# A fifth pair of output-weight blocks in seven products, joined weight sums, and one last store

## The chip, the cores and the metric

The kernel runs on the 8 cores of one Trainium2 chip, each with 256 of the 2048 rows and all of the weights; the cores do not talk to each other. The metric is the device time in microseconds of the slowest core.

## The reference

All arrays are fp32. For x of 2048 x 1024 and six weight matrices of 1024 x 1024 (`out_w` is 3072 x 1024):

```python
linear_out = x @ linear_w + linear_b
deep_out = silu(x @ deep1_w + deep1_b)
deep_out = silu(deep_out @ deep2_w + deep2_b)
cross_term = x * (x @ cross_w.T) + cross_b
cross_out = cross_term @ proj_w + proj_b
combined = concatenate([linear_out, deep_out, cross_out])
combined = (combined - bn_mean) * rsqrt(bn_var + BN_EPS) * bn_gamma + bn_beta
out = silu(combined @ out_w + out_b)
out = layernorm(out) * ln_gamma + ln_beta
```

## The kernel before

Every fp32 operand is split into a rounded high part (fp32r, made by ScalarE, ACT: a copy) and the remainder (made by VectorE, DVE: a subtraction), and a product is three matmuls on TensorE (PE): high x high, high x low, low x high. All orders are written out by hand, one in-order program per engine, joined by semaphores.

**Chunks.** The weights arrive as a stream of chunks c of 128 x 1024 fp32 (512 KB), loaded by the SyncE queue (SP) into six raw slots (`w_raw`, `RAW`), then split into six split buffers (`w_split`, `SPLIT`). Load c waits until the last split that reads slot c - 6 is done (`last_split_of`, line 354), and loads go out in order. ACT splits c (line 560) when it has landed, when PE has used chunk c - 6, and, for weight sums, when DVE has formed them. DVE then forms the low part (line 675), and PE starts on the chunk.

**Tiles.** Chunks 0 to 39 are the five layers deep1, cross, deep2, proj and linear, eight tiles t each. Around them ACT and DVE also turn each tile into activations: for tile t DVE does the tile's scaling (line 737), the low part of tile t - 1 (line 766), and the split of chunk t + 5. `x_split`, the split input, is read last by the linear tiles.

**Output product.** The combined activations (24 blocks q of 128: deep2 0 to 7, proj 8 to 15, linear 16 to 23) times `out_w`, for two row tiles of 128 and 1024 output columns in two halves of 512. A whole block costs PE 12 matmuls of 512 columns (line 463 to 468). For the deep2 blocks a Strassen-like scheme pairs block j with block j + 4: the 2 x 2 products (rows by columns) are done as seven products of 512 columns (lines 480 to 482, 21 matmuls instead of 24), which collect in seven banks of PSUM. It needs four sums of activations per pair (`sum_blocks`, done for all pairs at once) and four of weights (`sum_weights`, lines 687 to 692). A pair takes four steps of `z_chunks`: "left" (the two blocks' left halves), "corner" (a right half, after which DVE forms the weight sums in place), "T1T3" and "T2T4" (the sums, split like any chunk). Order before: four times a pair and two wholes (c40 to c63), then eight wholes (c64 to c71).

**Last six blocks.** The last `TAIL` = 6 blocks are done piece by piece of the output, so that the first pieces are finished (bias, silu, layer norm) while PE works on the later ones. Before PE begins them it waits for `products_done`: DVE must have read the products out of PSUM and combined them with the bias (`form_bases`, lines 771 to 790). In DVE's program `form_bases` stands behind the split of chunk `last_product` + 6, where `last_product` is the last pair's T2T4 chunk (c61; so behind c67), and it waits until PE has used that chunk.

**The end.** The last row tile is scaled and stored in three pieces, of 512, 256 and 256 columns (`finish`, line 861; the store is line 368).

## Time and profile before

| | |
|---|---|
| median of three runs | 191.45 us (lowest 191.2) |
| the profiled execution | 191.59 us |
| its span, slowest core | 189.8 us (cores 188.5 to 189.8) |
| granted TensorE clock, mean of a core | 0.987 to 0.995 |
| busy: PE, DVE, ACT | 181.3, 154.6, 119.0 us |
| bytes moved by DMA | 37.48 MB |

Times in the rows are microseconds from the span's start. A timeline row gives the start, the length of the group, the engine and line, and how many operations were merged (x6). Operations of one engine overlap by a little, so the cost of one in a row of them is the distance from its start to the next start, not its own length.

### The profile page before, as it was taken

How to read it: one execution, taken by the hardware profiler on the slowest of the kernel's cores; microseconds unless marked ns; L12 is line 12 of the kernel's file. 1: busy time of each engine (PE TensorE's matmuls, PEld its weight loads, DVE VectorE, ACT ScalarE, POOL GpSimd, SP SyncE). 2: the span in 40 equal slices, each digit the busy share in tenths (PEclk: the TensorE clock that was granted, in tenths of full speed). 3: DMA queues.
4: the chain of work that ended last, by engine and by line, in shares of the span. 5: the costliest groups of instructions: out<-in, count | busy, mean ns of one | idle time of the engine just before them, and what ended most of it. 6: DMA issues, size and time to landing. Idle time of an engine off the chain costs nothing.

```text
span 189.8 us, 2744 instructions; the slowest of 8 cores (188.5 to 189.8 us)
## 1 busy us (share of the span) xinstructions
PE 181.3 (96%) x962; PEld 157.0 (83%) x962; DVE 154.6 (81%) x239; ACT 119.0 (63%) x202; POOL 13.5 (7%) x24
## 2 busy tenths in 40 slices
PE   7899999999999999999999999999999999999950
PEld 7788888888888888888888888888888888888850
DVE  1285859769999877879998989999999878983684
ACT  4375659879899667589785786739384664421120
POOL 0000239610000000000000000000000000000310
PEclk9999999999999999999999999999999999999997
DMA  3999999999998775566667970084878599200033
GB/s 33 278 300 279 312 309 319 310 245 231 339 268 217 239 197 157 194 183 167 211 220 161 251 253 1 7 275 164 208 234 231 212 253 299 117 0 0 0 114 111
DMA packets 14910, 37.48 MB, mean 197 GB/s; under 512 B 1440, under 2 KB 5024, under 8 KB 14896
## 3 DMA queue, kind: packets, MB, share of 16 engines
q1 hardware_dynamic: 14432, 35.66, 63.8%
q0 software_dynamic: 464, 1.64, 3.8%
q8 instruction: 8, 0.13, 0.3%
q14 instruction: 6, 0.05, 0.1%
HBM read 36.25 MB, written 1.05 MB: 196 GB/s over the span
## 4 chain that ended last, share of the span: by engine, by line
PE 91%; DMA 3%; DVE 1%; SPq 1%; ACT 1%; DVEq 0%; issue 0%
PE bank L445 31%; PE bank L449 16%; PE bank L468 8%; PE bank L465 8%; PE bank L463 8%; PE bank L376 7%; PE bank L381 4%; PE bank L481 3%; PE bank L482 3%; PE bank L480 3%; DMA w_raw<-stream 3%; DVE bank L852 0%; DVEq L142 0%; SPq L351 0%; SPq L332 0%
## 5 line engine op out<-in xcount | busy, mean ns | idle before, releaser
L675 DVE TENSOR_TENSOR w_split<-w_raw,w_split 128x1024 fp32r<-128x1024 f32 x64 | 74.9, 1188 | 10.5 <-ACT w_split L560 10.1
L560 ACT ACTIVATE w_split<-w_raw 128x1024 fp32r<-128x1024 f32 x64 | 64.6, 1024 | 21.6 <-DMA w_raw<-stream 6.3
L445 PE MATMUL bank<-x_split,w_split 128*128 128x512 f32 x128 | 32.1, 392 | 0.0
L445 PEld LDWEIGHTS bank<-x_split,w_split 128*128 128x128 f32 x128 | 23.1, 189 | 4.2
L376 PE MATMUL bank<-x_split,w_split 128*128 128x512 f32 x64 | 19.1, 398 | 0.8 <-ACT w_split L547 0.8
L449 PEld LDWEIGHTS bank<-x_split,w_split 128*128 128x128 f32 x128 | 17.5, 191 | 1.2
L449 PE MATMUL bank<-x_split,w_split 128*128 128x256 f32 x128 | 17.9, 283 | 0.0
L666 DVE TENSOR_TENSOR w_split<-w_raw,w_split 128x512 fp32r<-128x512 f32 (+1 forms) x17 | 11.1, 660 | 7.5 <-ACT w_split L547 7.1
L445 PE MATMUL bank<-cross_split,w_split 128*128 128x512 f32 x64 | 16.0, 393 | 0.0
L445 PE MATMUL bank<-h_split,w_split 128*128 128x512 f32 x64 | 16.0, 393 | 0.0
L547 ACT ACTIVATE w_split<-w_raw 128x512 fp32r<-128x512 f32 (+1 forms) x17 | 10.2, 607 | 8.2 <-DMA w_raw<-stream 7.7
L465 PE MATMUL bank<-w_split,h_split 128*128 128x512 f32 (+1 forms) x38 | 13.5, 356 | 0.0
L463 PE MATMUL bank<-w_split,h_split 128*128 128x512 f32 (+1 forms) x38 | 13.5, 356 | 0.0
L376 PEld LDWEIGHTS bank<-x_split,w_split 128*128 128x128 f32 x64 | 11.1, 188 | 2.8 <-ACT w_split L547 1.2
L445 PEld LDWEIGHTS bank<-cross_split,w_split 128*128 128x128 f32 x64 | 11.5, 189 | 2.0
L445 PEld LDWEIGHTS bank<-h_split,w_split 128*128 128x128 f32 x64 | 11.5, 189 | 2.0
L468 PE MATMUL bank<-w_split,h_split 128*128 128x512 f32 (+1 forms) x38 | 12.9, 356 | 0.0
L594 ACT ACTIVATE lows<-bank,shift,scale 128x256 f32<-128x256 f32 x16 | 8.9, 558 | 5.9 <-PE bank L449 5.9
L463 PE MATMUL bank<-w_split,proj_norm 128*128 128x512 f32 x32 | 12.5, 389 | 0.0
L465 PE MATMUL bank<-w_split,proj_norm 128*128 128x512 f32 x32 | 12.5, 389 | 0.0
L381 PE MATMUL bank<-x_split,w_split 128*128 128x256 f32 x64 | 12.1, 281 | 0.0
L732 DVE TENSOR_TENSOR totals<-bank,lows 128x256 f32<-128x256 f32 x24 | 10.1, 419 | 2.1 <-ACT lows L589 2.1
(92 smaller groups left out, 284.3 us busy)
## 6 DMA issues: line engine op xcount, KB each, us to landing
w_raw<-stream SPq DMA_DIRECT2D x56, 512.0 KB, 6.4
w_raw<-stream SPq DMA_DIRECT2D x15, 256.0 KB, 8.3
x_raw<-x_t SPq DMA_DIRECT2D x8, 128.0 KB, 7.0
out<-y SPq DMA_DIRECT2D x3, 256.0 KB, 2.1
out_bias<-rows POOLq DMA_DIRECT2D x1, 512.0 KB, 7.6
ln_gamma<-rows POOLq DMA_DIRECT2D x1, 512.0 KB, 9.8
ln_beta<-rows POOLq DMA_DIRECT2D x1, 512.0 KB, 12.3
w_raw<-stream SPq DMA_DIRECT2D x2, 128.0 KB, 5.6
```

The costliest lines, as they stand in the source:

```text
L376: return nc.tensor.matmul(bank[:, b, :], w, act[:, k, :, :].rearrange("p h r -> p (h r)"), start=k == 0, stop=k == K - 1)
L381: return nc.tensor.matmul(bank[:, b, 0:R], w, act[:, k, 0, :], start=False, stop=False)
L445: nc.tensor.matmul(bank[:, t % BANKS, :], hi[:, k, :], source[layer][:, k, :, :].rearrange("p h r -> p (h r)"), start=k == 0, stop=False)
L449: last = nc.tensor.matmul(bank[:, t % BANKS, 0:R], lo[:, k, :], source[layer][:, k, 0, :], start=False, stop=k == K - 1)
L463: nc.tensor.matmul(z_out(p), hi, w_hi_part[:, p[1]:p[2]], start=start, stop=False, skip_group_check=joins)
L465: nc.tensor.matmul(z_out(p), hi, w_lo_part[:, p[1]:p[2]], start=False, stop=False, skip_group_check=joins)
L468: last = nc.tensor.matmul(z_out(p), lo, w_hi_part[:, p[1]:p[2]], start=False, stop=q in stops or p is WHOLE and q == tail - 1, skip_group_ ...
L547: nc.scalar.activation(lead(w_split[:, :, 0, :], i), lead(w_raw, i), ACT.Copy).then_inc(w_hi, 1)
L560: nc.scalar.activation(w_split[:, c % SPLIT, 0, at], w_raw[:, raw % RAW, at], ACT.Copy).then_inc(w_hi, 1)
L666: nc.vector.tensor_tensor(lead(w_split[:, :, 1, :], i), lead(w_raw, i), lead(w_split[:, :, 0, :], i).bitcast(F32), ALU.subtract).then_inc( ...
L675: nc.vector.tensor_tensor(w_split[:, c % SPLIT, 1, at], w_raw[:, raw % RAW, at], w_split[:, c % SPLIT, 0, at].bitcast(F32), ALU.subtract). ...
L732: nc.vector.tensor_tensor(total, part, low, ALU.add).then_inc(total_ready, 1)
```

## The change

Five things, in the code's order:

1. The order of the output product becomes `Z_ORDER`: pair, whole, whole, then three times pair, whole, then a pair of proj's blocks 8 and 12 (the fifth; c61 to c64), three wholes (c65 to c67) and the last six (c68 to c73). There are 74 chunks instead of 72; the bytes loaded are the same. `last_product` is now c64.
2. A pair is loaded as two plain chunks (block j, block j + 4): "B11" splits half of the first (512), "B2" all of the second (1024). The first two weight sums go, as one operation of 1024 columns, into a new buffer `t13`, where the second's slot is above the first's; else as two of 512.
3. proj's values are kept in `y` instead of a ring of four; after tile 34 DVE forms four sums of 128 columns of them, and behind c47 ACT and DVE split these into `x_split`.
4. `form_bases` has two operations of 1024, two of 512 and one of 512, instead of seven of 512, and stands behind `last_product` + 5 (c69).
5. The last two pieces are scaled by one operation and stored by one DMA.

```diff
-PAIRS = K // 2
+PAIRS = tuple(range(K // 2)) + (K,)
+Z_ORDER = "PWWPWPWPWPWWW" + "W" * TAIL
...
-STORES = ((0, 0, 512), (0, 512, 1024)) + tuple(p[:3] for p in Z_PIECES if p[0] == 1)
+STORES = ((0, 0, 512), (0, 512, 1024), (1, 0, 512), (1, 512, 1024))
...
-            def products(part, j, c):
-                if part == "left":
-                    product("P1", j, c, deep_norm, j, 0, 0)
-                    return product("P2", j, c, deep_norm, j + K // 2, 0, 1)
-                if part == "corner":
-                    return product("P3", j, c, sums_split, j + K // 2, 0, 1)
+            def products(part, q, c):
+                act, sums, k = dest[NORMED[q // K]], sums_split[q // K], q % K
+                if part == "B11":
+                    return product("P1", q, c, act, k, 0, 0)
+                if part == "B2":
+                    product("P2", q, c, act, k + K // 2, 0, 0)
+                    return product("P3", q, c, sums, k + K // 2, 0, 1)
...
+            def split_proj_sums_hi():
+
+                wait_tile(act, TILES - 1)
+                act.wait_ge(s2_summed, 4)
+                for to, of in zip(blocks_of(x_split[:, :, 0, :]), blocks_of(proj_vals)):
+                    nc.scalar.activation(to, of, ACT.Copy).then_inc(s2_hi, 1)
...
                 dve.wait_ge(w_ready, split_count(c))
-                nc.vector.tensor_tensor(b22, b22, b12, ALU.subtract).then_inc(w_summed, 1)
-                nc.vector.tensor_tensor(b12, b12, b11, ALU.subtract).then_inc(w_summed, 1)
-                dve.wait_ge(w_summed, 4 * j + 2)
-                nc.vector.tensor_tensor(b11, b22, b11, ALU.add).then_inc(w_summed, 1)
-                dve.wait_ge(w_summed, 4 * j + 3)
-                nc.vector.tensor_tensor(b21, b21, b11, ALU.subtract).then_inc(w_summed, 1)
+                if second > first:
+                    nc.vector.tensor_tensor(t13[:, :].rearrange("p (a n) -> p a n", a=2), w_raw[:, first:second + 1, N:D],
+                                            w_raw[:, first, :].rearrange("p (a n) -> p a n", a=2),
+                                            ALU.subtract).then_inc(w_summed, 1)
+                else:
+                    nc.vector.tensor_tensor(t13[:, 0:N], b12, b11, ALU.subtract)
+                    nc.vector.tensor_tensor(t13[:, N:D], b22, b12, ALU.subtract).then_inc(w_summed, 1)
+                done = sums_before(c)
+                dve.wait_ge(w_summed, done + 1)
+                nc.vector.tensor_tensor(b11, t13[:, N:D], b11, ALU.add).then_inc(w_summed, 1)
+                dve.wait_ge(w_summed, done + 2)
+                nc.vector.tensor_tensor(b12, b21, b11, ALU.subtract).then_inc(w_summed, 1)
...
+            def sum_proj_blocks():
+
+                (a11, a12), (a21, a22) = (blocks_of(proj_vals[:, :, r:r + P]) for r in (0, P))
+                dve.wait_ge(act_ready, 4 * K)
+                nc.vector.tensor_tensor(a22, a21, a22, ALU.add).then_inc(s2_summed, 1)
...
-                base_step(c11, p1, out_bias[:, 0:N])
-                base_step(c21, p6, c11)
+                base_step(c1, p1[:, None, :].to_broadcast([P, 2, N]), bias)
+                base_step(c2, p6[:, None, :].to_broadcast([P, 2, N]), c1)
+
+                base_step(c12, p5, c22)
                 base_step(c21, p7, c21)
-                base_step(c12, p1, out_bias[:, N:D])
-                base_step(c12, p6, c12)
-                base_step(c12, p5, c12)
                 nc.vector.tensor_tensor(c22, p7, c12, ALU.add).then_inc(products_done, 1)
...
+            BASES_BESIDE = last_product + SPLIT - 1
             for c in range(TILES + AHEAD, CHUNKS):
                 split_lo(c)
-                if c == last_product + SPLIT:
+                if c == TILES + AHEAD + 2 and PAIRS[-1] >= K:
+                    split_proj_sums_lo()
+                if c == BASES_BESIDE:
                     wait_chunk_used(dve, last_product)
...
-            for i in (2, 3, 4):
+            for i in (2, 3):
                 finish(i)
```

What this moves is seen in DVE's program at three places. The first is the second pair (c46 to c49 in both kernels): the splits `w_split<-w_raw`, and the sums in `w_raw`. Before:

```order
L675 TENSOR_TENSOR w_split<-w_raw,w_split 128x1024 x2
L675 TENSOR_TENSOR w_split<-w_raw,w_split 128x512
L687 TENSOR_TENSOR w_raw<-w_raw 128x512
L688 TENSOR_TENSOR w_raw<-w_raw 128x512
L690 TENSOR_TENSOR w_raw<-w_raw 128x512
L692 TENSOR_TENSOR w_raw<-w_raw 128x512
L675 TENSOR_TENSOR w_split<-w_raw,w_split 128x1024 x5
```

After, from c45 to c51 (`t` is `t13`, and `x_split<-y` are the two remainders of proj's sums):

```order
L704 TENSOR_TENSOR w_split<-w_raw,w_split 128x1024
L704 TENSOR_TENSOR w_split<-w_raw,w_split 128x512
L704 TENSOR_TENSOR w_split<-w_raw,w_split 128x1024
L716 TENSOR_TENSOR t<-w_raw 128x1024
L724 TENSOR_TENSOR w_raw<-t,w_raw 128x512
L726 TENSOR_TENSOR w_raw<-w_raw 128x512
L761 TENSOR_TENSOR x_split<-y,x_split 128x256 x2
L704 TENSOR_TENSOR w_split<-t,w_split 128x1024
L704 TENSOR_TENSOR w_split<-w_raw,w_split 128x1024 x2
L704 TENSOR_TENSOR w_split<-w_raw,w_split 128x512
```

The half split moved ahead of the full one, one sum of 1024 stands for two of 512, and only one whole follows before the next pair's B11.

The second place is the fifth pair, from its B2 (c62), and the bases (`spare`), in the program after:

```order
L704 TENSOR_TENSOR w_split<-w_raw,w_split 128x1024
L720 TENSOR_TENSOR t<-w_raw 128x512
L721 TENSOR_TENSOR t<-w_raw 128x512
L724 TENSOR_TENSOR w_raw<-t,w_raw 128x512
L726 TENSOR_TENSOR w_raw<-w_raw 128x512
L704 TENSOR_TENSOR w_split<-t,w_split 128x1024
L704 TENSOR_TENSOR w_split<-w_raw,w_split 128x1024 x6
L823 TENSOR_TENSOR spare<-bank,out_bias 128x1024
L823 TENSOR_TENSOR spare<-bank,spare 128x1024
L823 TENSOR_TENSOR spare<-bank,spare 128x512 x2
L842 TENSOR_TENSOR spare<-bank,spare 128x512
L704 TENSOR_TENSOR w_split<-w_raw,w_split 128x1024 x4
```

Before, the fourth pair's last split and the bases stood so (the eight splits are c60 to c67):

```order
L675 TENSOR_TENSOR w_split<-w_raw,w_split 128x1024 x8
L771 TENSOR_TENSOR spare<-bank,out_bias 128x512
L771 TENSOR_TENSOR spare<-bank,spare 128x512 x2
L771 TENSOR_TENSOR spare<-bank,out_bias 128x512
L771 TENSOR_TENSOR spare<-bank,spare 128x512 x2
L790 TENSOR_TENSOR spare<-bank,spare 128x512
L675 TENSOR_TENSOR w_split<-w_raw,w_split 128x1024 x4
```

In both, four splits are left behind the bases. Ahead of them stand six splits after the last pair's final one (c62 to c67) in the kernel before, and five (c65 to c69) in the one after.

## Rows read from the trace of the kernel before

**Rows 1.** The page, part 1: busy us (share of the span) of each engine.

```profile
PE 181.3 (96%) x962; PEld 157.0 (83%) x962; DVE 154.6 (81%) x239; ACT 119.0 (63%) x202; POOL 13.5 (7%) x24
```

**Rows 2.** The page, part 4: the chain that ended last, by engine.

```profile
PE 91%; DMA 3%; DVE 1%; SPq 1%; ACT 1%; DVEq 0%; issue 0%
```

**Rows 3.** Windows: length, then PE, PEld, DVE, ACT, POOL busy (count), PEclk, DMA share, GB/s.

```profile
125.00:130.00 5.00, 5.00 (x24) 4.14 (x23) 4.90 (x7) 1.58 (x2) 0.00 (x0) 1.00 0.91 276
...
165.00:170.00 5.00, 5.00 (x26) 4.25 (x25) 4.96 (x7) 1.06 (x1) 0.00 (x0) 1.00 0.00 0
```

**Rows 4.** Timeline, PE: start us, us, engine, line, operation, operands.

```profile
120.12 0.40 PE L480 MATMUL bank<-w_split,deep_norm 128*128 128x512 f32 x1
...
166.39 0.28 PE L463 MATMUL bank<-w_split,h_split 128*128 128x256 f32 x1
...
182.84 0.28 PE L468 MATMUL bank<-w_split,h_split 128*128 128x256 f32 x1
```

**Rows 5.** Timeline, DVE, last tiles; in brackets: idle before, and its releaser.

```profile
111.01 1.23 DVE L675 TENSOR_TENSOR w_split<-w_raw,w_split 128x1024 fp32r<-128x1024 f32 x1 [0.44 <-ACT w_split L560]
...
112.15 1.22 DVE L714 TENSOR_TENSOR cross_split<-x_raw,cross_split 128x1024 fp32r<-128x1024 f32 x1
113.28 0.48 DVE L737 SCALAR_TENSOR_TENSOR vals<-bank,scale,lows 128x256 f32<-128x256 f32 x1
...
114.01 0.69 DVE L675 TENSOR_TENSOR w_split<-w_raw,w_split 128x512 fp32r<-128x512 f32 x1
```

**Rows 6.** Timeline, DVE, output product.

```profile
122.18 1.23 DVE L675 TENSOR_TENSOR w_split<-w_raw,w_split 128x1024 fp32r<-128x1024 f32 x1 [0.25 <-ACT w_split L560]
...
126.65 0.69 DVE L687 TENSOR_TENSOR w_raw<-w_raw 128x512 f32<-128x512 f32 x1
127.26 0.69 DVE L688 TENSOR_TENSOR w_raw<-w_raw 128x512 f32<-128x512 f32 x1
127.98 0.69 DVE L690 TENSOR_TENSOR w_raw<-w_raw 128x512 f32<-128x512 f32 x1
...
129.31 6.50 DVE L675 TENSOR_TENSOR w_split<-w_raw,w_split 128x1024 fp32r<-128x1024 f32 x6
...
156.94 2.51 DVE L675 TENSOR_TENSOR w_split<-w_raw,w_split 128x1024 fp32r<-128x1024 f32 x2 [1.11 <-ACT w_split L560]
159.37 0.68 DVE L771 TENSOR_TENSOR spare<-bank,out_bias 128x512 f32<-128x512 f32 x1
...
164.32 4.65 DVE L675 TENSOR_TENSOR w_split<-w_raw,w_split 128x1024 fp32r<-128x1024 f32 x4
```

**Rows 7.** Timeline, ACT, output product.

```profile
129.48 4.42 ACT L560 ACTIVATE w_split<-w_raw 128x1024 fp32r<-128x1024 f32 x5 [0.39 <-DVE w_raw L692]
...
155.84 1.06 ACT L560 ACTIVATE w_split<-w_raw 128x1024 fp32r<-128x1024 f32 x1 [1.46 <-DMA w_raw<-stream]
```

**Rows 8.** Line 357: landing of loads issued at 121.2, 131.8, 150.3; of all from 95.

```profile
DMA to landing us min/median/max: 4.4/4.4/4.4
...
DMA to landing us min/median/max: 4.9/4.9/4.9
...
L357 SPq DMA_DIRECT2D w_raw<-stream x1: 328/328/328, 150.3 to 150.3; - x1
...
DMA to landing us min/median/max: 5.5/5.5/5.5
...
DMA to landing us min/median/max: 4.4/7.3/9.0
```

**Rows 9.** Timeline, DVE, the end; groups by shape, line 861; windows, the last us.

```profile
185.65 1.52 DVE L861 SCALAR_TENSOR_TENSOR y<-bank,rstd,ln_beta 128x512 f32<-128x512 f32 x3
...
L861 DVE SCALAR_TENSOR_TENSOR y<-bank,rstd,ln_beta 128x512 f32<-128x512 f32 x1 | 0.7, 742 | 0.0
...
187.00:187.50 0.50, 0.00 (x0) 0.00 (x0) 0.18 (x1) 0.00 (x0) 0.00 (x0) 1.00 0.47 176
187.50:188.00 0.50, 0.00 (x0) 0.00 (x0) 0.00 (x0) 0.00 (x0) 0.00 (x0) 0.66 1.03 379
```

More of the change, by code:

```diff
@@ L45 @@
 PARAMS = 17 * K
-PAIRS = K // 2
+PAIRS = tuple(range(K // 2)) + (K,)
 PRODUCT_BANK = {"P1": 0, "P2": 1, "P3": 2, "P5": 3, "P7": 4, "P6": 5, "P4": 6}
+Z_ORDER = "PWWPWPWPWPWWW" + "W" * TAIL
 def z_chunks():
-    raw, others = 0, list(range(K, 3 * K))
-    for j in range(PAIRS):
-        for part, of in (("left", raw), ("corner", raw + 1), ("T1T3", raw + 1), ("T2T4", raw)):
-            yield part, j, of
-        raw += 2
-        for _ in range(2):
+    raw, pairs = 0, list(PAIRS)
+    others = [q for q in range(3 * K) if q not in PAIRS and q - K // 2 not in PAIRS]
+    for kind in Z_ORDER:
+        if kind == "P":
+            q = pairs.pop(0)
+            for part, of in (("B11", raw), ("B2", raw + 1), ("T1T3", raw + 1), ("T2T4", raw)):
+                yield part, q, of
+            raw += 2
+        else:
             yield "whole", others.pop(0), raw
             raw += 1
-    for q in others:
-        yield "whole", q, raw
-        raw += 1
 Z_CHUNKS = tuple(z_chunks())
-Z_RAWS = tuple((part, at) for part, at, _ in Z_CHUNKS if part in ("left", "corner", "whole"))
+FIRST_WHOLE = next(q for part, q, _ in Z_CHUNKS if part == "whole")
+Z_RAWS = tuple(q for kind, q, _ in Z_CHUNKS if kind == "whole" or kind == "B11"
+               for q in ((q,) if kind == "whole" else (q, q + K // 2)))
 CHUNKS = TILES + len(Z_CHUNKS)
@@ L135, in chunk_columns @@
 def chunk_columns(c):
-    return slice(D // 2, D) if part_of(c) == "corner" else slice(0, D)
+    return slice(0, D // 2) if part_of(c) == "B11" else slice(0, D)
 def rec_tower(nc, x_t, stream, params, rows, out):
@@ L296, in value_of, with sums_before, raw_view, blocks_of @@
             layer, m = layer_of(t)
-            return deep_vals[:, m, :] if layer == "deep2" else vals[:, t % RING, :]
+            if layer in ("deep2", "proj"):
+                return (deep_vals if layer == "deep2" else proj_vals)[:, m, :]
+            return vals[:, t % RING, :]
+        def sums_before(c):
+            return 3 * PAIRS.index(Z_CHUNKS[c - TILES][1])
+        def raw_view(c):
+            return t13 if part_of(c) == "T1T3" else w_raw[:, raw_of(c) % RAW, :]
+        def blocks_of(tensor):
+            n = sum(q >= K for q in PAIRS)
+            return [tensor[:, at:at + n] for at in (0, K // 2)]
         def wait_bank_read(eng, t):
@@ L354, in _ @@
                 sp.wait_ge(w_ready, split_count(last_split_of(c - RAW)))
[L355 to L364 removed]
+                sp.dma_start(w_raw[:, c % RAW, :], stream[c if c < TILES else TILES + Z_RAWS[c - TILES]]).then_inc(
+                    w_loaded[c % RAW], 16)
             for i, (r, lo, hi) in enumerate(STORES):
@@ L461, in z_step @@
                 for p in pieces:
-                    start = starts or p is WHOLE and q == K
+                    start = starts or p is WHOLE and q == FIRST_WHOLE
                     nc.tensor.matmul(z_out(p), hi, w_hi_part[:, p[1]:p[2]], start=start, stop=False,
@@ L471, in z_step, with product @@
                 return last
-            def product(name, j, c, act, k, r, half):
+            def product(name, q, c, act, k, r, half):
                 b = PRODUCT_BANK[name]
@@ L678, in split_lo @@
                     sum_weights(c)
             def sum_weights(c):
-                j = Z_CHUNKS[c - TILES][1]
-                first, second = (w_raw[:, raw_of(i) % RAW, :] for i in (c - 1, c))
-                b11, b21 = first[:, 0:N], first[:, N:D]
-                b12, b22 = second[:, 0:N], second[:, N:D]
+                first, second = (raw_of(i) % RAW for i in (c - 1, c))
+                b11, b12 = w_raw[:, first, 0:N], w_raw[:, first, N:D]
+                b21, b22 = w_raw[:, second, 0:N], w_raw[:, second, N:D]
@@ L835, in piece_stats, with store_parts @@
                     nc.vector.bn_stats(stats[:, r, at // Q, :], part).then_inc(stats_ready, 1)
+            def store_parts(i):
+                r, lo, hi = STORES[i]
+                to, gamma, beta = y[:, r, lo:hi], ln_gamma[:, lo:hi], ln_beta[:, lo:hi]
+                if i < 3:
+                    return z_out(Z_PIECES[2]) if r else to, to, gamma, beta
+                b, n = Z_PIECES[3][3], (hi - lo) // 2
+                return (bank[:, b:b + 2, 0:n],) + tuple(a.rearrange("p (b n) -> p b n", b=2) for a in (to, gamma, beta))
             def centre(r):
@@ L844, in centre @@
                 if r:
[L845 to L848 removed]
+                    parts = [(store_parts(i)[0], store_parts(i)[2]) for i in (2, 3)]
                 else:
```

91 lines of the change are left out of this document (51 added, 40 removed).

## The prediction

> **What bounds the kernel now.** I read the page's busy times first: the reader is to see that TensorE (PE) is busy 96% of the span and VectorE (DVE) 81% [rows 1]. The chain that ended last is 91% PE [rows 2]. The windows then show the output product (from 120 us on) with PE busy 5.00 of 5 us at the granted clock 1.00, and DVE at 4.90 and 4.96 of the same 5 us [rows 3]. So PE sets the time, but DVE is close behind, and a change that gives work from PE to DVE has to be costed on both. The PE rows give PE's rate: its first product matmul starts at 120.12, the first of the last six K-blocks at 166.39 [rows 4]. Between them stand 4 pairs of 21 matmuls and 10 whole blocks of 12, 204 in all: 46.27/204 = 0.2268 us each, with no gap.
>
> **PE's gain.** The fifth pair does with 21 matmuls what two whole blocks did with 24. With 5 x 21 + 8 x 12 = 201 matmuls the last six blocks could begin at 120.12 + 201 x 0.2268 = 165.71: 0.68 us earlier. Nothing else on PE is removed.
>
> **DVE's prices.** Start to start, a 1024 split costs 1.13 (112.15 to 113.28); the two tile steps of 256 that follow cost 0.73 (113.28 to 114.01), 0.40 and 0.33 [rows 5]. A 512 operation costs 0.61 (126.65 to 127.26), and 0.72 where the next must wait for its result (127.26 to 127.98), so such a wait is 0.11; the four sums of a pair cost 2.66 (126.65 to 129.31) [rows 6]. The new joined sum of 1024 is not in the trace; below it cannot cost less than the 1024 split at 1.13, above not more than the two sums it replaces, 0.61 + 0.72 = 1.33. I take 1.13 + 0.11 = 1.24, as it has the split's size, type and operand count. Sums then cost 1.24 + 0.72 + 0.61 = 2.57. But pairs three and five have their second buffer below their first (slots 5 and 0), so they keep two operations and 2.66. The edit saves 0.09 for three pairs: next to nothing.
> The second half of a pair is two splits, 2.26, and 0.12 more: ScalarE (ACT) starts the T2T4 split at 129.48, after the last sum, and needs 1.06 [rows 7]. A pair is then 0.61 (B11) + 1.24 (B2 and a wait) + 2.57 or 2.66 + 2.38 = 6.80 or 6.89.
>
> **DVE against PE.** Before, a pair and two wholes cost DVE 6.89 + 2.26 = 9.15 against PE's 45 x 0.2268 = 10.21: DVE gains 1.06 per round. After, the second to fourth rounds hold one whole: 7.93 to 8.02 against 33 x 0.2268 = 7.48. DVE loses about 0.5 a round.
> Up to c44 (the first whole block) little shifts. Added are the four proj sums of 128 columns, not in the trace: half of a 256's 0.33 plus the wait 0.11 is the floor, 0.28, a 256 with its wait, 0.44, the ceiling; I take 0.31, nearer the floor, because the size is half, and 1.15 for four (1.0 to 1.7). The first block's 512 saves 0.52, the second's 1024 adds 0.52 less 0.09. That is 1.1, and the cover is DVE's idle time at 111.01 (0.44 of it, and what follows is late by less) and at 122.18 (0.25), both waits for ACT [rows 5, 6]. Walking the rows with these prices, the proj sums and the smaller split bring DVE to 113.2 instead of 113.28, the larger block and its sums to 117.7 instead of 114.01 + 0.72 + 2.66 = 117.4, and c44 to 122.2, where it starts at 122.18 now. Upper end: 0.5 later.
> From there: c44, the last tile's 0.33 and c45 end at 122.2 + 1.13 + 0.33 + 1.13 = 124.8. Pair two with the two proj remainders of 256 (2 x 0.33, which hide the 0.12): 7.34, to 132.1. Whole 133.3, pair three 140.2, whole 141.3, pair four 148.1, whole 149.2, pair five 156.1; its last split itself ends at 156.2. PE wants that split (c64) after 159 matmuls, at 120.12 + 36.06 = 156.2, and the one before it (c63) 1.36 earlier at 154.8, where DVE ends at 154.9. So PE waits 0.1 to 0.2 there, but DVE's lead is used up. Before, DVE ended the same place (the issue at 150.3 follows it [rows 8]) 3.9 us ahead of PE: 166.39 less 54 matmuls is 154.1.
>
> **The bases, where I see the loss.** PE may not begin the last six blocks before form_bases has read the products and written the bases. Now: bases from 159.37 to about 164.4 (the split after it starts at 164.32), 2.0 us before PE asks at 166.39 [rows 6, 4]. After: PE ends c64 at 157.7, has three wholes (8.16) instead of four, and asks at 165.85. form_bases stands behind the split of c69. That block's raw buffer is the one of B11 of the fifth pair, so its load is issued only when c64 is split, at 156.2. The first load of such a burst landed after 4.4, 4.9 and 5.5 us, all loads after 4.4 to 9.0 [rows 8]. I take 5.1, between the last two, since loads just ahead of it still move, as at 150.3. Landed at 161.3; ACT starts at once (150.3 + 5.5 = 155.8, started 155.84) and DVE 1.10 later (156.94) [rows 7, 6]; so 162.45, and form_bases at 163.6. Its operations: two of 1024 with a wait, 2 x 1.24 (ceiling: the four of 512 at 0.72 that they stand for, 2.88; floor 2.26), two of 512 with a wait 1.44, the last 0.69: 4.6 for 4.95 now. PE goes on at 168.2, after a stall of 2.35. Against 166.39 that is 1.8 later, the 0.68 already in it.
> Then DVE splits c70 to c73 from 168.1 and ends at 172.7; PE wants c73 after six matmuls of half the columns (0.68) and 15 of 0.2268, at 172.3: 0.4 more. Now DVE has 1.6 to spare there.
> **The end.** The last two pieces are finished in one operation: now 512, 256, 256 take 1.52 from 185.65; after, 512's 0.64 start to start and one of 512 at 0.74: 0.14 less, and the last store goes out that much earlier [rows 9].
> **Sum.** 1.8 + 0.4 - 0.15 = 2.05 on the profiled execution's 191.59 (its span is 189.8, 1.8 lie around it; the runs' median 191.45 is 0.1% lower): 193.6, which I round to 193.7.
>
> **A rule weighed.** The rows give 4.4 to 5.5 us for the first load of a burst [rows 8]. The Trainium skill ("DMA: Bandwidth & Descriptors", section "Anatomy of one DMA") fits a transfer, on the GpSimd path, with 2.0 us plus its bytes over 436 GB/s; an estimate from it for 512 KB is 3.2 us. By that the stall would be 1.9 shorter and the time about 191.8; no load of this trace was that quick, so the rows decide.
>
> **Rivals.** *Not slower: no stall before the last six blocks.* If c69's load comes early enough, or DVE keeps some lead, by 2.35 us together, PE goes on at 165.85; what then counts is the shorter PE work, 191.59 - 0.68 + 0.15 - 0.15 = 190.9. For it: DVE's prices are tight rows, and small waits that I counted may vanish. Against: the quickest landing saves 0.7 and the floors of the unknown operations another 0.6. It decides from 2.35 on; anything between gives 191 to 193.
> *DVE falls further behind.* At the ceilings (proj sums 0.5 later, joined operations 0.1 each, landing at 6.2, halfway to the 7.3 of all loads) the stall is over 4 us: 195.5. Against: no row asks for all of that together.
> *The clock falls in the gap.* PE would stand for over 2 us in front of 16.7 us of matmuls (166.39 to 183.1). In the rows PE's last matmul starts at 182.84, and the clock is still 1.00 at 187.5, then falls to the lower level, 1.2 GHz [rows 4, 9]. Matmuls at that level would take twice as long: from nothing to 16.7 more. I take 2, for 4 us of work done in that state: 195.7. The Trainium skill ("TensorE: Matmul & The Clock Gate", section "HAM oscillation") has a long enough gap between matmuls put the clock back to its low level; the end of this trace agrees, behind a longer rest than I expect here.
>
> **Chances.** Forecast (a stall of 1.5 to 3.3 us, 192.8 to 194.7) 0.66; no or a small stall (190.7 to 192.8) 0.20; DVE further behind 0.08; clock 0.06. A measurement of this kernel tells 2% from no change, here 187.6 and 195.3. Faster has only what I can't think of, 0.01; slower the last two cases at most, 0.13; within 2% 0.86. The range runs from the no-stall case, 190.7, to 195.4.
>
> **What would show it.** In the profile after: PE's idle time in front of the first matmul of the last six blocks, about 2.3 us, released by DVE's last base operation (right), or none (wrong); form_bases starting after a wait of DVE for ACT and of ACT for a w_raw load; DVE's end of c64 at 156 and PE's start of c64 right behind; 201 matmuls in between; 1024 sums at 1.2; the last finishing operation at 0.74. If c64 is split by 153 or the load lands within 3 us, the prediction is wrong.

## The result and the profile after

The changed kernel takes 195.48 us (median; 194.95 to 196.14), the kernel before, timed beside it, 191.45 (191.20 to 191.82). The ratio is 1.022, with a 95% interval of 1.0195 to 1.0241: the loss is clear of noise, though the interval still reaches the border of 2%. The forecast was 193.7 and "within 2%", and the time lies just above its range, which ends at 195.4. The profiled execution took 195.08 us, with a span of 193.2 on its slowest core, core 6. All rows below are of that core where no other is named. Executions in a second, slower state, in which some cores have a lower granted clock than the others, are left out of all comparisons, which leaves eight of the runs below without one.

The page of the kernel after, part 1, beside [rows 1], and part 4, beside [rows 2]:

```profile
PE 181.2 (94%) x959; PEld 156.2 (81%) x959; DVE 159.5 (83%) x245; ACT 121.2 (63%) x206; POOL 13.3 (7%) x24
...
PE 76%; DVE 11%; DMA 6%; ACT 3%; issue 1%; SPq 1%; DVEq 0%; ACTq 0%
```

PE is busy as long as before (181.3), although it does less: there is a stretch in which it works more slowly. The chain that ended last, 91% PE before, now runs through DVE and a DMA as well. Its steps, in order of time (start, length, what), show where it leaves PE:

```profile
154.52 1.24 DVE w_split L704
...
155.77 5.65 DMA w_raw<-stream
...
161.44 1.07 ACT w_split L580
...
162.67 1.01 issue
163.68 1.23 DVE spare L823
```

DVE's split of c64 (154.52) frees the slot, the load into it takes 5.65, ACT and DVE split c69, and then `form_bases` begins. DVE's timeline, beside [rows 6]; in brackets the idle time before and its releaser:

```profile
154.52 5.77 DVE L704 TENSOR_TENSOR w_split<-w_raw,w_split 128x1024 fp32r<-128x1024 f32 x5
162.54 1.23 DVE L704 TENSOR_TENSOR w_split<-w_raw,w_split 128x1024 fp32r<-128x1024 f32 x1 [2.25 <-ACT w_split L580]
163.68 1.22 DVE L823 TENSOR_TENSOR spare<-bank,out_bias 128x1024 f32<-128x1024 f32 x1
164.93 2.67 DVE L823 TENSOR_TENSOR spare<-bank,spare 128x1024 f32<-128x1024 f32 x3
167.64 0.69 DVE L842 TENSOR_TENSOR spare<-bank,spare 128x512 f32<-128x512 f32 x1
168.25 4.62 DVE L704 TENSOR_TENSOR w_split<-w_raw,w_split 128x1024 fp32r<-128x1024 f32 x4
```

ACT's timeline, beside [rows 7], names what it waits for, a load:

```profile
161.44 1.06 ACT L580 ACTIVATE w_split<-w_raw 128x1024 fp32r<-128x1024 f32 x1 [3.16 <-DMA w_raw<-stream]
```

And PE's, beside [rows 4]: the first product matmul, the last one ahead of the last six blocks, and what follows:

```profile
119.44 0.40 PE L499 MATMUL bank<-w_split,deep_norm 128*128 128x512 f32 x1
...
165.13 0.61 PE L487 MATMUL bank<-w_split,h_split 128*128 128x512 f32 x2
168.38 0.58 PE L482 MATMUL bank<-w_split,h_split 128*128 128x256 f32 x1 [2.64 <-DVE spare L842]
...
169.84 0.63 PE L482 MATMUL bank<-w_split,h_split 128*128 128x512 f32 x1
170.26 0.63 PE L484 MATMUL bank<-w_split,h_split 128*128 128x512 f32 x1
...
171.51 0.40 PE L484 MATMUL bank<-w_split,h_split 128*128 128x512 f32 x1
171.74 0.39 PE L487 MATMUL bank<-w_split,h_split 128*128 128x512 f32 x1
...
186.32 0.28 PE L487 MATMUL bank<-w_split,h_split 128*128 128x256 f32 x1
```

PE stands for 2.64 us in front of the last six blocks, released by the last base operation (`spare`, L842). Behind the gap a 512 takes 0.42 to 0.43 from start to start, and from 171.51 on 0.23 again. The windows (columns as in [rows 3]; the clock is the number behind POOL's) say why:

```profile
125.00:130.00 5.00, 5.00 (x24) 4.14 (x23) 4.90 (x7) 2.29 (x3) 0.00 (x0) 1.00 0.92 288
165.00:170.00 5.00, 2.36 (x11) 1.90 (x10) 4.90 (x6) 3.18 (x3) 0.00 (x0) 0.80 0.32 129
167.00:168.00 1.00, 0.00 (x0) 0.00 (x0) 0.97 (x2) 0.81 (x1) 0.00 (x0) 1.00 0.05 20
168.00:169.00 1.00, 0.61 (x3) 0.62 (x4) 1.00 (x2) 0.95 (x1) 0.00 (x0) 0.52 0.00 0
169.00:170.00 1.00, 1.00 (x6) 1.00 (x6) 1.00 (x2) 0.11 (x1) 0.00 (x0) 0.50 0.00 0
170.00:171.00 1.00, 1.00 (x4) 0.81 (x3) 1.00 (x2) 0.00 (x0) 0.00 (x0) 0.50 0.00 0
171.00:172.00 1.00, 1.00 (x5) 0.75 (x5) 1.00 (x2) 0.00 (x0) 0.00 (x0) 0.77 0.00 0
```

The granted clock is still 1.00 from 167 to 168, with no matmul at all, and stands at 0.50, the lower of TensorE's two levels (1.2 of 2.4 GHz), from about 168 to 171.5. So PE pays for the gap twice: once by waiting, and once by 3 us of work at half speed.

This differs by core. The same places of all eight cores, where z is a core's first product matmul (119.44 above; 118.9 to 120.1 before). In the kernel before every core stood at z + 46.27 for the first of the last six blocks, and needed 16.73 from there to the end of its last matmul.

| core | bases begin | gap, us | last six begin | clock 164 to 172 | last six take | span |
|---|---|---|---|---|---|---|
| 5 | z + 42.83 | 1.28 | z + 47.54 | 1.00 | 17.25 | 190.1 |
| 3 | z + 43.02 | 1.47 | z + 47.72 | 1.00 | 17.26 | 190.6 |
| 0 | z + 43.09 | 1.54 | z + 47.80 | 1.00 | 17.25 | 190.6 |
| 7 | z + 43.20 | 1.63 | z + 47.91 | 1.00 | 17.27 | 190.5 |
| 2 | z + 43.86 | 2.33 | z + 48.56 | 1.00 | 17.27 | 191.6 |
| 4 | z + 44.20 | 2.65 | z + 48.91 | 0.80 | 18.44 | 192.9 |
| 1 | z + 44.23 | 2.68 | z + 48.93 | 0.79 | 18.41 | 193.0 |
| 6 | z + 44.24 | 2.64 | z + 48.94 | 0.79 | 18.22 | 193.2 |

Every core has the gap, by as much as its load of c69 is late. Three have the fallen clock too, and these end last. Core 2, with a gap of 2.33 (2.35 forecast) and its clock kept, has a span of 191.6, close to the 191.9 of the forecast (189.8 + 2.05); the metric takes core 6.

### The profile page after: what moved, and what is told of

It reads as the page before. It is cut to its first block, busy times and chain, and to the rows that moved or that the text cites. A ratio compares the mean times of both kernels' runs of the same rounds, so it can differ in the third digit from the quotient of the medians.

```text
span 193.2 us, 2756 instructions; the slowest of 8 cores (190.1 to 193.2 us)
## 1 busy us (share of the span) xinstructions
PE 181.2 (94%) x959; PEld 156.2 (81%) x959; DVE 159.5 (83%) x245; ACT 121.2 (63%) x206; POOL 13.3 (7%) x24
## 4 chain that ended last, share of the span: by engine, by line
PE 76%; DVE 11%; DMA 6%; ACT 3%; issue 1%; SPq 1%; DVEq 0%; ACTq 0%
PE bank L464 30%; PE bank L468 16%; PE bank L395 7%; DMA w_raw<-stream 6%; DVE w_split L704 5%; PE bank L482 5%; PE bank L487 4%; PE bank L484 4%; PE bank L400 4%; ACT w_split L580 2%; DVE spare L823 2%; PE bank L499 2%; PE bank L501 2%; PE bank L500 2%; DVE w_raw L724 1%
## 5 line engine op out<-in xcount | busy, mean ns | idle before, releaser
L704 DVE TENSOR_TENSOR w_split<-w_raw,w_split 128x1024 fp32r<-128x1024 f32 (+1 forms) x61 | 70.4, 1178 | 9.2 <-ACT w_split L580 8.8
L580 ACT ACTIVATE w_split<-w_raw 128x1024 fp32r<-128x1024 f32 (+1 forms) x61 | 60.5, 1015 | 8.4 <-DMA w_raw<-stream 6.9
L468 PE MATMUL bank<-x_split,w_split 128*128 128x256 f32 x128 | 17.8, 282 | 0.0
L482 PE MATMUL bank<-w_split,h_split 128*128 128x512 f32 (+1 forms) x38 | 14.3, 377 | 2.6 <-DVE spare L842 2.6
L484 PE MATMUL bank<-w_split,h_split 128*128 128x512 f32 (+1 forms) x38 | 14.0, 369 | 0.0
L580 ACT ACTIVATE w_split<-t 128x1024 fp32r<-128x1024 f32 x5 | 5.3, 1062 | 13.2 <-issue 9.6
L487 PE MATMUL bank<-w_split,h_split 128*128 128x512 f32 (+1 forms) x38 | 13.4, 369 | 0.0
L987 POOL TENSOR_TENSOR rstd<-mv,ln_eps 128x1 f32<-128x1 f32 x2 | 1.4, 706 | 148.2 <-DVE mv L908 148.2
```

Source lines behind the costliest of these rows:

```text
L468: last = nc.tensor.matmul(bank[:, t % BANKS, 0:R], lo[:, k, :], source[layer][:, k, 0, :], start=False, stop=k == K - 1)
L482: nc.tensor.matmul(z_out(p), hi, w_hi_part[:, p[1]:p[2]], start=start, stop=False, skip_group_check=joins)
L484: nc.tensor.matmul(z_out(p), hi, w_lo_part[:, p[1]:p[2]], start=False, stop=False, skip_group_check=joins)
L487: last = nc.tensor.matmul(z_out(p), lo, w_hi_part[:, p[1]:p[2]], start=False, stop=q in stops or p is WHOLE and q == tail - 1, skip_group_ ...
L580: nc.scalar.activation(w_split[:, c % SPLIT, 0, at], raw_view(c)[:, at], ACT.Copy).then_inc(w_hi, 1)
L704: nc.vector.tensor_tensor(w_split[:, c % SPLIT, 1, at], raw_view(c)[:, at], w_split[:, c % SPLIT, 0, at].bitcast(F32), ALU.subtract).then_ ...
```

## The experiments

The theory is the forecast's: DVE's lead is used up, so c69's load is issued late, and the bases behind its split hold PE up; now with a second half, the clock that falls in the gap. Rivals are that other parts of the change cost the time, and that the clock costs nothing, because a core that is late ends last anyway. Ratios are to the kernel before on the same chip, with 95% intervals.

### The change without the fifth pair

```diff
-PAIRS = tuple(range(K // 2)) + (K,)
-Z_ORDER = "PWWPWPWPWPWWW" + "W" * TAIL
+PAIRS = tuple(range(K // 2))
+Z_ORDER = "PWWPWWPWWPWWWW" + "W" * TAIL
```

> The kernel after without its fifth pair: four pairs, two whole blocks between and six behind the last two pairs' wholes as in the kernel before, but with the joined weight sums, the plain loads, the shorter form_bases behind the fifth split after the last pair, and the one last store. Theory (the fifth pair's work on VectorE and the order around it are the loss; the small edits are worth 0.15 us): 191.3 us (190.9 to 191.8), no gap before the last six blocks. Rival (the joined sums, their extra buffer or the new loads cost time): over 193.

Measured: 191.27, ratio 0.9985 (0.996 to 1.001). All cores begin the last six at z + 46.27 without a gap, as before. The parts that are left (joined sums, bases in fewer operations, the last store) cost nothing that shows; the loss comes with the fifth pair, the order it brings and its sums of proj's values, which this kernel leaves out as well.

### The bases one split earlier, and one later

```diff
-            BASES_BESIDE = last_product + SPLIT - 1
+            BASES_BESIDE = last_product + SPLIT - 2
```

> The kernel after, with form_bases one chunk earlier in VectorE's program (behind the split of c68, whose load was issued long before, instead of c69). Theory (the loss is the wait of form_bases for c69's load, and the TensorE clock that falls in that gap): form_bases starts at about 160.2 instead of 163.7, TensorE's gap of 2.6 us in front of the last six blocks is gone, 0.75 us come back as a wait for c73's split, no core's clock falls; 192.0 us (191.5 to 192.6). Rival (VectorE's work alone is the bound, wherever the bases stand): the same gap reappears before c69 to c73, 194 us or more.

Measured: 192.2, ratio 1.004 (1.002 to 1.007). c68's load does not wait for c64, so nothing stands between c68's split and the bases. DVE, core 0 (z = 118.86):

```profile
153.94 5.77 DVE L704 TENSOR_TENSOR w_split<-w_raw,w_split 128x1024 fp32r<-128x1024 f32 x5
159.62 1.22 DVE L823 TENSOR_TENSOR spare<-bank,out_bias 128x1024 f32<-128x1024 f32 x1
...
164.19 5.76 DVE L704 TENSOR_TENSOR w_split<-w_raw,w_split 128x1024 fp32r<-128x1024 f32 x5
```

The bases begin at z + 40.76 on all cores, and PE goes on at z + 46.10 without a gap, at clock 1.00. One number in the code takes the ratio from 1.022 to 1.004. It doesn't make the change pay: PE begins the last six 0.17 earlier than before, not 0.68 (201 matmuls without a wait would end at z + 45.59), since 0.43 goes in one wait at z + 35.1 for the split of the fifth pair's T1T3 chunk, c63, counted from start to start; and the last six take 17.8 instead of 16.73, because DVE, with five splits left behind the bases, hands over c71 to c73 late.

The other way, `last_product + SPLIT`, puts the bases behind c70:

> The kernel after, with form_bases one chunk later (behind c70, the second load that waits for the fifth pair). Theory (the bases wait for a load): c70's load lands about 2.0 us later than c69's (ScalarE starts it at 163.4 instead of 161.4), the gap grows to about 4.6 us on the slowest cores, the clock falls on nearly all cores; 197.5 us (196.5 to 199). Rival (VectorE's work is the bound): 195.5 as after.

Measured: 198.39, ratio 1.038 (1.030 to 1.045). The gaps are 2.64 to 4.99 us, and the clock fell on seven of the eight cores. PE of core 4, with the longest gap, and of core 1, the one whose clock stayed:

```profile
170.82 0.58 PE L482 MATMUL bank<-w_split,h_split 128*128 128x256 f32 x1 [4.99 <-DVE spare L842]
171.20 0.42 PE L484 MATMUL bank<-w_split,h_split 128*128 128x256 f32 x1
```

```profile
168.60 0.39 PE L482 MATMUL bank<-w_split,h_split 128*128 128x256 f32 x1 [3.44 <-DVE spare L842]
168.83 0.28 PE L484 MATMUL bank<-w_split,h_split 128*128 128x256 f32 x1
```

Core 1 needs 16.84 for the last six, the others 18.1 to 19.45. So the place of the bases is the cause, one step each way: 192.2, 195.5, 198.4.

### A seventh raw slot

```diff
-RAW = 6
+RAW = 7
```

(To make room, `ln_beta` lies on `totals` and is loaded later; the split buffers stay six.)

> The kernel after with seven raw slots instead of six (ln_beta, loaded later, takes the place of a buffer that is free by then): c69's load then follows the split of c60 instead of c64; the bases stand where they stood, behind c69. Theory (the gap is the wait of the bases for c69's load, which the slot holds back): VectorE goes from c68 to c69 without a wait, the bases start at about z+41.9 instead of z+43 to z+44.2 (z is a core's first product matmul), the gap is 0.5 us or less, no clock falls; what stays is VectorE's own lateness, about 1 us: 192.0 us (191.4 to 192.7). Rival (the slot has nothing to do with it; VectorE alone): 195.5 as after.

Measured: 192.2, ratio 1.006 (1.003 to 1.008). In DVE's program only the sums of pairs three and five change: with seven slots they are joined too, and c64's split starts 0.14 earlier. The main thing is that c69's load no longer waits for c64. DVE and PE of core 0 (z = 119.01; cores 1 to 3, 6 and 7 agree to 0.04):

```profile
153.94 6.90 DVE L704 TENSOR_TENSOR w_split<-w_raw,w_split 128x1024 fp32r<-128x1024 f32 x6
160.76 1.22 DVE L823 TENSOR_TENSOR spare<-bank,out_bias 128x1024 f32<-128x1024 f32 x1
```

```profile
165.47 0.39 PE L482 MATMUL bank<-w_split,h_split 128*128 128x256 f32 x1 [0.34 <-DVE spare L842]
```

Six splits in a row without a wait, bases at z + 41.75, a gap of 0.3, the clock at 1.00. This shows the chain: slot, load, split of c69, bases. DVE's own work, which hardly changed, is not what makes the gap. With the load early, the remaining loss is the gap of 0.3 and 17.26 for the last six, 0.53 more than before: the wait for c73.

### What the fallen clock costs

Ten matmuls by a zero weight keep PE at work in the gap (the lines that make the tile `zeros` at the start are left out here):

```diff
+            pe.wait_ge(zeros_ready, 1)
+            for _ in range(10):
+                nc.tensor.matmul(bank[:, 1, :], zeros[:, :], lin_norm[:, 0, :, :].rearrange("p h r -> p (h r)"),
+                                 start=False, stop=False, skip_group_check=True)
```

> The kernel after, with ten matmuls of a zero weight tile (512 columns each, 2.27 us in all, they add zeros to a bank that is still collecting) in front of the wait for the bases. The gap stays, but TensorE is busy in it. Theory (part of the loss is the clock that falls in the gap on some cores): the matmul after the gap starts when it did, the clock stays 1.00 on every core, the slowest core's last matmuls at 0.43 us each are gone; 1.5 to 1.9 us less than after, 193.7 us (193.2 to 194.2). Rival (the clock is no part of it): 195.5 as after.

Measured: 195.42, ratio 1.022 (1.015 to 1.030); the 193.7 expected of it missed. The clock was kept, on all eight cores of the profile, and the time was not lower. The loads landed later in this profile than in the one above, with bases at z + 44.85 to 45.33 on cores 0, 2 and 6, where the latest above was z + 44.24. To weigh the clock alone, a core with an equally late load is needed. The changed kernel was run again:

> The kernel after, beside the filled one on the same chip: 195.5 us. Theory (the slowest core is one with a late load and a fallen clock): the slowest cores of the profile are those with a gap of 2.6 us or more and matmuls of 0.43 us behind it.

Measured: 196.4 (194.8 to 197.0), ratio 1.025 (1.020 to 1.031), and its profile (the second profile, below) has such cores: without any filling, the bases begin at z + 44.8 to 45.1 on four of them, so the filling isn't what makes a load late. Core 2 with the filling (bases z + 45.33) and core 4 without (z + 45.13), PE:

```profile
165.51 2.50 PE L546 MATMUL bank<-h_split,zeros 128*128 128x512 f32 x10
169.41 0.39 PE L484 MATMUL bank<-w_split,h_split 128*128 128x256 f32 x1 [1.41 <-DVE spare L849]
```

```profile
169.00 0.39 PE L482 MATMUL bank<-w_split,h_split 128*128 128x256 f32 x1 [3.55 <-DVE spare L842]
```

and their windows, the filled one first:

```profile
170.00:172.00 2.00, 2.00 (x12) 1.70 (x11) 2.00 (x3) 0.00 (x0) 0.00 (x0) 1.00 0.00 0
```

```profile
170.00:172.00 2.00, 2.00 (x6) 1.59 (x6) 2.00 (x3) 0.00 (x0) 0.00 (x0) 0.52 0.00 0
```

Twelve matmuls against six in two microseconds. The filled core's last matmul ends at z + 67.28, the other's at z + 68.30, from bases that began 0.2 earlier. Around z + 44.8 it is z + 66.8 (filled, cores 0 and 6) against z + 68.0 and z + 69.2 (cores 7 and 0 of the second profile). That core 0, in windows:

```profile
168.00:170.00 2.00, 1.02 (x5) 1.03 (x5) 1.97 (x4) 1.17 (x2) 0.00 (x0) 0.57 0.00 0
170.00:172.00 2.00, 2.00 (x7) 1.71 (x7) 2.00 (x3) 0.00 (x0) 0.00 (x0) 0.50 0.00 0
172.00:174.00 2.00, 2.00 (x6) 1.52 (x6) 2.00 (x3) 0.00 (x0) 0.00 (x0) 0.50 0.00 0
174.00:176.00 2.00, 2.00 (x8) 1.57 (x7) 0.82 (x3) 0.00 (x0) 0.00 (x0) 0.72 0.00 0
```

The clock is at 0.50 there for nearly 7 us. All cores of the three profiles can be weighed in the same way, by the time from the first base operation to the last matmul. It is 21.95 to 21.98 us on the eleven cores that had a gap left and kept their clock, filled or not, and 22.84 to 24.38 on the nine where the clock fell. So the fall costs a core with an equal load 0.9 to 2.4 us. An estimate of its share of the kernel's time: with that taken off each core, the slowest span would be 192.2 instead of 193.2 in the first profile, and 192.8 instead of 195.1 in the second; the rest of the loss stays without it.

How often the clock falls is seen in the nine executions of the changed kernel that have spans and clocks by core: 34 of 72 cores have a mean granted clock below 0.985, which no core of the kernel before nor of the two kernels above without a gap has; their median span is 193.1, that of the other 38 is 190.8, and the slowest core was one of the 34 in all nine. With the filling it is 1 of 40 cores, the slowest of its execution. A lower time with the filling was not shown, though: the slowest span averages 194.0 over these nine and 193.8 over the five with the filling, whose loads were not the same. That a late load alone can bring a core to 193.5 is shown by the filled core 0.

### The same kernel where TensorE is slower

One more pair of runs came to a chip on which every core, in either kernel, was granted a mean clock of about 0.89 (some windows 0.81), so that their times stand only beside each other.

> The changed kernel itself, beside the other on the same chip: 195.6 (the nine executions so far give 194.8 to 197.0), a mean clock under 0.985 on about half of the cores, the slowest core among these.

Measured: 203.84 against 204.51 for the kernel before, ratio 0.997 (0.9945 to 1.0001). The expectation, made for the usual clock, doesn't fit, but the profile bears on the theory from another side. The loads are as late as ever; DVE and PE of core 7 (z = 128.19):

```profile
170.70 1.22 DVE L704 TENSOR_TENSOR w_split<-w_raw,w_split 128x1024 fp32r<-128x1024 f32 x1 [1.71 <-ACT w_split L580]
171.84 1.22 DVE L823 TENSOR_TENSOR spare<-bank,out_bias 128x1024 f32<-128x1024 f32 x1
...
176.41 4.62 DVE L704 TENSOR_TENSOR w_split<-w_raw,w_split 128x1024 fp32r<-128x1024 f32 x4
```

```profile
177.78 0.62 PE L487 MATMUL bank<-w_split,h_split 128*128 128x512 f32 x2
178.23 0.28 PE L482 MATMUL bank<-w_split,h_split 128*128 128x256 f32 x1
```

The bases still begin at z + 42.3 to 44.8 over the cores, but PE needs to z + 49.5 to 50.1 for its 201 matmuls, and no core has a gap. Without the gap the loss is gone. A gain is not shown, as the interval reaches 1.0001; the three matmuls that the fifth pair saves would be worth 0.4% here (3 x 0.25 us, an estimate from 201 matmuls in 50 us).

Two kernels with filling matmuls ran beside it, the first with six for the ten above, the second with fourteen and the bases behind c70:

```diff
-            for _ in range(10):
+            for _ in range(6):
```

> The changed kernel with six matmuls of 512 columns by a zero weight (6 x 0.2268 = 1.36 us) put in PE's program ahead of the wait for the bases; they add nothing to the products. The shortest gap seen behind the fifth pair was 1.26 us, so nearly all of it lies in idle time on every core. If the fallen clock is worth what the rows say (1.0 us and more in the last six blocks of a core where it falls): the mean granted clock is 0.985 or more on nearly every core, the slowest core's span is 0.8 us below that of the changed kernel, and the time is 194.8, with the rest of the loss (3 us) left to the late load. If the clock is worth nothing because a late core is slow anyway: the clock comes back and the time stays within 0.2 of the changed kernel's.

```diff
-            for _ in range(10):
+            for _ in range(14):
...
-            BASES_BESIDE = last_product + SPLIT - 1
+            BASES_BESIDE = last_product + SPLIT
```

> The bases behind the split of c70, where the gaps were 2.6 to 5.0 us and the clock fell on nearly every core, with fourteen matmuls by a zero weight (3.18 us) ahead of the wait. If the fallen clock costs: the clock stays at 0.985 or more on most cores, the last six blocks take 16.8 instead of 18.1 to 19.4 us behind the gap, and the time is 196.6, about 1.8 under the 198.4 of the same kernel without them. If it costs nothing in the end: 198.4.

Measured: ratios 1.003 (1.001 to 1.005) and 1.013 (1.008 to 1.018). Where no core of the changed kernel has a gap, the first's filling is only work, and the pair tells nothing of the clock's share.

### The bases at c68, and two pieces at once

With the bases behind c68, PE still waits for DVE in the last six blocks. Here PE takes the first two pieces of each of the last six blocks together, so that it asks for c70 to c73 later:

```diff
-            BASES_BESIDE = last_product + SPLIT - 1
+            BASES_BESIDE = last_product + SPLIT - 2
...
+            for q in range(tail, 3 * K):
+                pe.wait_ge(w_ready, split_count(chunk_of(q)))
+                for piece in Z_PIECES[:2]:
...
```

> The kernel with the bases behind c68 (192.2 us), and TensorE does the first two of the last pieces together, block by block, so that it asks for c73 about 4 us later. Theory (there the fifth pair's remaining loss is 1.05 us of waiting for the splits of c69 to c73, and 0.5 us in the pairs): from the first matmul behind the bases to the last 16.75 us instead of 17.8 on all cores, 191.1 us (190.8 to 191.6), 0.1 to 0.2% under the kernel before. Rival (the first row tile's normalization, now 4 us later, comes into the last pieces' way): no better than 192.2.

Measured: 191.7, ratio 1.001 (0.998 to 1.005). The last six take 16.73 again, and PE ends 0.17 earlier than before; but from PE's last matmul to the end of the span it is now 7.2 to 7.9 us over the cores (7.4 on core 7, the slowest) where it was 6.6 to 7.0. The first two pieces, which make up the first row tile, now end together and later, and the chain that ended last on core 7 runs through their statistics and scaling on DVE, from 174.35 on. The loss is gone; a gain was not found.

### Runs without a comparison

The edits of these eight are those above (a seventh slot; the bases behind c70 with twenty filling matmuls, or fourteen; the changed kernel; ten filling matmuls, or six). Their median times, 211 to 217 us beside 211 to 212 of the kernel before, are not used.

> The kernel after with seven raw slots instead of six (ln_beta, loaded later, takes the place of a buffer that is free by then): c69's load then follows the split of c60 instead of c64, all five pairs have joined sums, the bases stand where they stood. Theory (the gap is the wait of the bases for c69's load, which the slot holds back): VectorE goes from c68 to c69 without a wait, the bases start at about z+41.9 instead of z+43 to z+44.2 on all cores (z is the first product matmul), the gap is 0.5 us or less, no clock falls; what stays is VectorE's own lateness, about 1 us in all: 192.0 us (191.4 to 192.7). Rival (loads or clock have nothing to do with the slot; VectorE alone): 195.5 as after.

> The kernel with the bases behind c70 (198.4 us), with twenty matmuls of a zero weight tile (4.5 us) in front of the wait for the bases. Theory (the clock falls in the gap and costs about 1.1 to 2.2 us from the first matmul behind the gap to the last on cores where it fell): that stretch is 17.3 us on all cores instead of 18.1 to 19.5, the clock stays 1.00; 196.7 us (196.0 to 197.4). Rival (the filling is no help in time, as in the run with ten, 195.4): 198.4.

> The kernel after once more, for the comparison with the filled one on the same chip: 195.5 us. Theory (the slowest core is one with a late load and a fallen clock): in the profile the slowest cores are again those with a gap of 2.6 us or more.

> The kernel after with ten zero matmuls in the gap once more, on the same chip as after. The first time its profiled execution had late loads (bases at z+44.9 to z+45.3 on the slow cores, z+44.2 in after), which hid what the clock gave. Theory (that was chance of the loads): about 1 us less than after, ratio to it 0.993 to 0.997. Rival (the filling itself delays the loads): no difference from after, and again bases past z+44.8.

> The kernel after with ten matmuls of a zero weight tile in the gap, beside after on the same chip. Theory (the fallen clock costs the slowest core 1.0 to 1.2 us behind the gap, and the late loads of the first such run were chance): from the first matmul behind the gap to the last 17.3 us on all cores, about 1 us less than after, 194.5 us. Rival (the filling itself delays the loads): no difference from after, and again bases past z+44.8 on the slow cores.

> The changed kernel with six matmuls of 512 columns by a zero weight (6 x 0.2268 = 1.36 us) put in PE's program ahead of the wait for the bases; they add nothing to the products. The shortest gap seen behind the fifth pair was 1.26 us, so nearly all of it lies in idle time on every core, which ten such matmuls (2.27 us) did not. If the fallen clock is worth what the rows say (1.0 us and more in the last six blocks of a core where it falls): the mean granted clock is 0.985 or more on nearly every core, the slowest core's span is 0.8 us below that of the changed kernel on the same chip, and the time is 194.8, with the rest of the loss (3 us) left to the late load. If the clock is worth nothing because a late core is slow anyway: the clock comes back and the time stays within 0.2 of the changed kernel.

> The changed kernel itself, beside the two others on the same chip: 195.6 (the nine executions so far give 194.8 to 197.0), a mean clock under 0.985 on about half of the cores, the slowest core among these.

> The bases behind the split of c70, where the gaps were 2.6 to 5.0 us and the clock fell on nearly every core, with fourteen matmuls by a zero weight (3.18 us) ahead of the wait. If the fallen clock costs: the clock stays at 0.985 or more on most cores, the last six blocks take 16.8 instead of 18.1 to 19.4 us behind the gap, and the time is 196.6, about 1.8 under the 198.4 of the same kernel without them. If it costs nothing in the end: 198.4.

The fifth of them had one execution like those above, 194.4 us for 194.5 expected; it is among the five with the filling, and proves nothing alone.

## Why the prediction missed, step by step

**Right: the place and the chain.** The gap stands in front of the last six blocks, released by the last base operation, behind a DVE wait for ACT and an ACT wait for a load. Forecast and measured: bases at 163.6 and 163.68, PE going on at 168.2 and 168.38, a gap of 2.35 and 2.64. These come out closer than they are, because core 6 began the product 0.68 earlier than the core of the profile before (119.44, 120.12). Counted from z, PE goes on at 48.94 instead of 48.08.

**Right: DVE's small prices.** Its timeline, first piece of the output product:

```profile
108.88 0.29 DVE L749 TENSOR_TENSOR y<-y 128x128 f32<-128x128 f32 x1
109.20 0.29 DVE L751 TENSOR_TENSOR y<-y 128x128 f32<-128x128 f32 x1
...
114.51 1.22 DVE L716 TENSOR_TENSOR t<-w_raw 128x1024 f32<-128x1024 f32 x1
115.77 0.69 DVE L724 TENSOR_TENSOR w_raw<-t,w_raw 128x512 f32<-128x512 f32 x1
...
189.13 1.40 DVE L926 SCALAR_TENSOR_TENSOR y<-bank,rstd,ln_beta 128x512 f32<-128x512 f32 x2
```

The joined sum costs 1.26 (taken: 1.24), a proj sum 0.32 to 0.33 (0.31), the last finish 1.40 instead of 1.52 (a gain of 0.12; taken 0.14). The bases took 4.70 for 4.6, and the wait for c73 is 0.53 for 0.4 on the cores that kept their clock. Somewhat more off: c64's split freed its slot at z + 36.33 (155.77) for z + 36.1, and PE's waits for the pairs' splits take 0.5 for 0.1 to 0.2 (46.10 against 45.59 where the bases stand behind c68), which the gap hides here.

**Mis-sized: the landing, "I take 5.1".** On core 6 it was 5.65, on cores 2 and 4 of the second profile 6.5. With c64's split 0.2 later, this makes 0.8 of the 0.86 that PE was late. The 5.1 lies between two of one core's bursts, [rows 8], though the time is that of the slowest of eight cores. In the trace of before the first load of these three bursts lands after 3.1 to 5.5 us over all cores; after, from c69's issue to ACT's start it is 4.28 on core 5 and 5.65 to 5.68 on cores 4, 6 and 1, which are the first line and the last three of the table. The slowest core's 5.5 was the value to take. The forecast's remark that no load of the trace was as quick as 3.2 us also holds only for the one core that was read: core 4's first load of the last burst landed after 3.1.

**Left out of the sum: the clock.** "The clock falls in the gap" was a rival at 0.06, against a forecast that needed a gap of 2.35 on the slowest core. It is what happened, on the three cores that ended last. Priced at 2 there, it cost 1.0 on core 6: the last six took 18.22 instead of 17.25. That this rival's time, 195.7, stands so near the measured 195.5 is luck: the price was twice too high, and the later load made up for it. The 1.0 is less than the 1.7 that 3.4 us at half clock would cost, as the slowed PE no longer waits for c73. This is the step that failed: the sum let PE go on at full rate behind a gap of 2.35. It leaned on the one rest of the trace, the end, where the clock was still 1.00 for a longer time, [rows 9]. The Trainium skill ("TensorE: Matmul & The Clock Gate", section "HAM oscillation") has a long enough gap between matmuls set the clock back and the work behind it run at the low level; the windows from 168 to 171.5 agree.

**The account, from z, on the slowest core.** Before: 189.8 - 120.12 = 69.68. After: 193.2 - 119.44 = 73.76, so 4.08 longer, where 2.05 was forecast. The parts: PE going on 2.67 later (forecast 1.81), the last six 1.49 longer (0.4), the end 0.08 shorter (0.15). So of the 2.0 beyond the forecast the fallen clock makes 1.0 and the later load, with c64's split, 0.8. By chance core 6 began its product early, which gave 0.68 back.

**The rivals.** "No stall" happened on no core of the two profiles at the usual clock, and on all eight cores of the chip with the lower one. "DVE further behind" asked for proj sums and joined operations at their ceilings; none came near, and only its late landing occurred.

## What to carry to other kernels

Where an edit gives PE less to do and DVE more, look for the next instruction that PE waits for whose own input is a load issued late. Here the bases stood behind a load that waits for the last pair in both kernels, and before they had 2 us to spare; the fifth pair brought that load's issue from 16.1 us ahead of the moment at which PE asks (150.3, 166.39) to 10.0 us (155.77, 165.75). Price such a load by the slowest core's landing, not by the median of the one core you read, when the metric is the slowest core. A gap in PE has a second price behind it, when the clock falls: put it into the sum as soon as the gap is of the size at which any core may pay it, and read PE's clock there in windows of 1 us, since the busy time looks full at either level.

## What the runs showed of the hardware

- The clock's fall does not go by the length of the gap alone: it fell at gaps of 2.64, 2.65 and 2.68 us in one execution and not at 2.33, but also not at 3.44 on a core of another (the bases behind c70, core 1).
- It is still granted as 1.00 through most of the gap, and is down when the matmuls begin or a little behind (near 170 on core 4 of the second profile, a microsecond after its first).
- On one chip all eight cores ran both kernels at a mean granted clock near 0.89, in stretches of 1.00 and of 0.81, and a 512 matmul took 0.26 in the latter (0.2268 elsewhere). The Trainium skill ("TensorE: Matmul & The Clock Gate", section "Seeing it yourself") puts dense matmuls on three or more cores of a die at 13/16 of the clock; the 0.81 agrees, and the profile after, with all eight cores at work and the clock at 1.00 from 125 to 130, does not.
